# Taking every dummy matmul out of a six-stage transformer kernel

**Profiler page.** One profiled execution on the slowest core, in us unless ns is written; L12 is line 12 of the kernel. 1 busy time (PEld: TensorE's weight loads), 2 busy tenths in 40 slices (PEclk: granted clock), 3 DMA queues, 4 the chain that ended last, 5 costly groups with the idle time before them and its releaser, 6 DMA issues.

```text
span 300.1 us, 4049 instructions; the slowest of 8 cores (290.7 to 300.1 us)
## 1 busy us (share of the span) xinstructions
PE 270.1 (90%) x1480; PEld 210.0 (70%) x1480; DVE 182.9 (61%) x378; ACT 182.5 (61%) x290; POOL 134.5 (45%) x109
## 2 busy tenths in 40 slices
PE   5497999798999999899899998999599999899985
PEld 3385769565665656688697777888477877688864
DVE  3137256569766612466737875677666777757664
ACT  1499471373665677799800887888301649688850
POOL 4534602307512210865811299887611010088781
PEclk9999799769999999999957999999869999999996
DMA  6999040000000000000400034444100000444431
GB/s 119 277 330 312 22 97 12 0 0 1 0 2 2 0 2 0 0 2 1 91 17 0 0 66 107 99 111 115 31 1 0 2 0 16 100 105 111 113 82 38
DMA packets 8324, 17.90 MB, mean 60 GB/s; under 512 B 736, under 2 KB 2032, under 8 KB 8048
## 3 DMA queue, kind: packets, MB, share of 16 engines
q1 hardware_dynamic: 8304, 17.64, 23.0%
HBM read 7.94 MB, written 0.26 MB: 27 GB/s over the span
## 4 chain that ended last, share of the span: by engine, by line
PE 63%; ACT 13%; DVE 10%; DMA 5%; POOL 4%; issue 3%; SPq 1%; POOLq 1%; DVEq 0%; ACTq 0%
PE psum L195 5%; PE psum L199 5%; PE psum L196 5%; ACT ffn_g L373 5%; PE psum L272 5%; PE psum L263 5%; PE psum L137 4%; PE psum L781 4%; PE psum L264 4%; PE psum L746 4%; ACT ffn_gh L377 4%; PE psum L802 3%; POOL ffn_scaled L592 3%; DMA kept_L_w_raw<-in_L_w 3%; PE psum L298 2%
## 5 line engine op out<-in xcount | busy, mean ns | idle before, releaser
L498 DVE TENSOR_TENSOR ffn_gl<-ffn_g,ffn_gh 128x1024 fp32r<-128x1024 f32 x48 | 63.7, 1327 | 32.8 <-ACT ffn_gh L377 32.7
L373 ACT ACTIVATE ffn_g<-psum,small_s 128x512 f32<-128x512 f32 x96 | 62.3, 684 | 26.0 <-PE psum L199 25.9
L592 POOL TENSOR_TENSOR ffn_scaled<-ffn_scaled,ffn_scaled 128x512 f32<-128x512 f32 x28 | 53.4, 1909 | 36.0 <-DVE ffn_scaled L512 35.0
L377 ACT ACTIVATE ffn_gh<-ffn_g 128x1024 fp32r<-128x1024 f32 x48 | 50.9, 1060 | 1.5
L512 DVE TENSOR_TENSOR ffn_scaled<-psum,ffn_rep 128x512 f32<-128x512 f32 x36 | 24.9, 691 | 24.1 <-DMA ffn_rep<-cwt 11.6
L196 PE MATMUL psum<-xTh,kept_L_w_low 128*128 128x512 f32 x96 | 38.8, 404 | 0.0
L264 PE MATMUL psum<-ffn_gh,kept_L_w_low 128*128 128x512 f32 x84 | 33.2, 395 | 0.0
L1385 POOL TENSOR_TENSOR kept_L_w_low<-kept_L_w_raw,high_L_w 128x512 fp32r<-128x512 f32 x16 | 28.9, 1834 | 5.5 <-DVE cw L488 5.5
L892 ACT ACTIVATE probs_pT<-psum 128x512 f32<-128x512 f32 (+1 forms) x48 | 23.2, 528 | 12.7 <-PE psum L781 10.5
L949 DVE TENSOR_REDUCE neg_max<-psum 128x2 f32<-128x1024 f32 (+3 forms) x32 | 25.0, 820 | 9.6 <-PE psum L752 9.4
L131 POOL TENSOR_TENSOR ln_rstd<-ln_ve,neg_half 128x2 f32<-128x2 f32 x12 | 8.7, 724 | 44.6 <-DVE ln_ve L100 44.4
(11 more groups left out here) (194 smaller groups left out, 528.8 us busy)
## 6 DMA issues: line engine op xcount, KB each, us to landing
ffn_rep<-cwt SPq DMA_DIRECT2D x36, 256.0 KB
kept_L_w_raw<-in_L_w SPq DMA_DIRECT2D x2, 2048.0 KB, 15.6
kept_L_w_raw<-in_L_w SPq DMA_DIRECT2D x8, 256.0 KB, 8.3
cos_sin<-in_cos_sin SPq DMA_DIRECT2D x1, 512.0 KB, 18.9
kept_L_proj_raw<-in_L_proj SPq DMA_DIRECT2D x1, 320.0 KB, 18.2
X_s<-in_X SPq DMA_DIRECT2D x1, 256.0 KB, 3.2
kept_L_qkvo_raw<-in_L_qkvo SPq DMA_DIRECT2D x1, 256.0 KB, 7.7
out<-X_s SPq DMA_DIRECT2D x2, 128.0 KB, 1.9
```

What stands on the lines that cost most here:

```text
L373: a.activation(m.g[s % RING][:, k, :], H[n % HBANKS], ACT.Gelu, bias=w.b1[:, n:n + 1]).then_inc(sig["g_done"], 1)
L377: a.activation(m.gh[s % RING][:, :, :], m.g[s % RING][:, :, :], ACT.Copy).then_inc(sig["gh"], 1)
L498: v.tensor_tensor(m.gl[s % RING][:, :, :], m.g[s % RING][:, :, :], f32(m.gh[s % RING][:, :, :]), ALU.subtract).then_inc(sig["gl"], 1)
L592: g.tensor_tensor(now, now, last, ALU.add).then_inc(sig["summed"], 1)
```

**Old kernel.**

- time, median of 2 runs: 302.54 us (302.02 to 303.06)
- profiled execution: 301.92 us
- its span on the slowest core (core 4): 300.1 us
- spans of the 8 cores: 290.7 to 300.1 us
- dummy matmuls (L137): 160, 273 ns in the median, the first 2.9 us and the last 241.9 us into the span

**Task.**

```python
x = x + 0.5 * L0_ffn(layernorm(x))     # router with hidden layer, 4 experts of 128-512-128, all computed densely
x = x + L0_attn(layernorm(x))          # 16 heads of 8, causal
x = x + 0.5 * L0_ffn(layernorm(x))
x = x + 0.5 * L1_ffn(layernorm(x))     # 16 experts of 128-256-128, top 2, all computed densely
x = x + L1_attn(layernorm(x))          # one head of 128, rotary positions
x = x + 0.5 * L1_ffn(layernorm(x))
```

**Patch.** All calls of `keep_warm`, the helper itself and its constants go; nothing else moves.

```diff
-def keep_warm(t, m, bank, n):
-
-    for _ in range(n):
-        t.matmul(bank[:, 0:2 * P], m.ident_b[:, :], m.mask_b[:, :], start=True, stop=True)
...
     def average(g):
-        if g == GROUPS - 1:
-            keep_warm(t, m, m.bank[5], WARM_OUTPUT[0])
         t.wait_ge(sig["pv_out"], g + 1)
...
     def output():
-        keep_warm(t, m, m.bank[5], WARM_OUTPUT[1])
         t.wait_ge(sig["o"], GROUPS)
...
                 ins.then_inc(sig["o_turned"], 1)
-        keep_warm(t, m, m.bank[5], WARM_OUTPUT[2])
         for j in range(CH):
             t.wait_ge(sig["oh"], j // HT + 1)
...
     project_v()
-    keep_warm(t, m, out[0], WARM_SCORES)
...
-WARM = ((2, 14), (2, 24), (5, 24), (2, 24), (2, 24), (5, 24))
-WARM_OUTPUT, WARM_SCORES = (6, 6, 6), 8
...
             for k, (stage, run) in enumerate(STAGES):
-                keep_warm(t, m, m.bank[WARM[k][0]], WARM[k][1])
                 if k == 0:
```

**Outcome.** The edit cost 3.3% of the run time.

The kernel without dummies takes 310.01 us in the median (11 runs) against 302.71 us (10 runs). The ratio is 1.033, with a 95% interval of 1.027 to 1.039: slower.

The account below looks back on a forecast made before the run. TensorE was taken to bound most of the kernel, the layernorm the stage boundaries. Extra half clock cost 12.9 us, less 1.5 us freed: 11.4 us, about 314 us, rounded to 313, between 305 and 322.

Parts of the forecast that it names:

- Removal frees 1.5 us: At the stage boundaries, dummies hold TensorE past the last normalized tile: 1.05 us back at the fourth, 1.5 us in sum.
- 28 us more at half clock: Stages beginning at about 119, 160, 220 and 240 us: about 7 us of busy TensorE each at 0.50 clock.
- The first two stages were cold at their start already and add little.: Stages one and two: already at low clock when they begin, so removing their dummies adds little time.
- 0.46 us for each us at half clock: Price of half clock, from cores 4 and 1: 36.0 against 15.7 us at half clock, spans 9.4 us apart.
- The sum: Whole kernel: 28 x 0.46 is 12.9 us, less 1.5 us freed, or 11.4 us slower, about 314 us.
- the point: Whole kernel: 313 us, rounded from about 314 us for what stays hidden behind ScalarE.
- The other side: Stage boundaries: clock survives or soon recovers from 3 us gaps; 5 us or less extra half clock, about 303 us; within 2%: 26%.

**Why the prediction was right in its direction and its range, and which steps missed.**

**The main cause.** The change made the kernel slower through TensorE's clock. Without dummies TensorE idles 1.6 to 2.9 us at a time in front of stages two to six while the layernorm runs, and the granted clock stands at 0.50 (1.2 of 2.4 GHz) for the stage's first matmuls or falls to it a few us into them. A core spent 63.6 us at half clock (one minus its mean clock, times its span, over 0.5) instead of 26.3 us and took 305.8 us instead of 293.8 us in the mean; the kernel took 310.01 us instead of 302.71 us. With the 134 dummies ahead of the stages kept and the 26 inside the attentions out it took 301.18 us, as before (301.66 us); with the 26 kept and the 134 out, 308.70 us. With all 160 kept but cut from 256 to 16 columns it took 308.80 us, so the array's activity in the gap counts, not the instructions' presence. With only the 24 ahead of the fourth stage put back, that stage's length came back most of the way (60.8 us; 64.2 without, 59.4 before), while the others stayed long.

**Removal frees 1.5 us.** This was for dummies that hold TensorE when the normalized tiles are ready. It was right, and a little low. From the layernorm's first reciprocal root to the first copy of the turned tiles, the fifth and sixth stages went from 3.26 and 3.02 us to 1.99 and 2.36 us: 1.9 us. With 8 and 6 dummies fewer at these places, 1.5 us came back there with the clock as before; in the whole it is below what the runs can tell (ratio 0.9986, 0.992 to 1.005).

**28 us more at half clock, about 7 us in each of stages three to six.** Right in the sum: they went from 12.6 us (0.0 + 4.8 + 1.7 + 6.1) to 43.0 us (7.8 + 15.4 + 8.4 + 11.4), 30 us more. They lost 2.1, 4.8, 1.6 and 2.3 us, 10.8 us in all. Which stages would newly fall and which would only stay low longer came out in part. The fifth did stay low longer: on every core the clock had fallen already before, at an idle time of 2.28 us in the tail of the fourth stage, and the low stretch grew from 6.8 us to 10.2 or 13.7 us. The fourth did not: six of the eight cores began it at full clock with the dummies and lost it anew without them. The sixth lost it anew on every core, as forecast. At the third, four cores fell before its front, at the end of the first attention.

**"The first two stages were cold at their start already and add little."** This step failed for the second stage, which grew from 65.8 to 68.9 us, with 14.5 us at half clock instead of 2.0. It was read from the slowest core, which indeed was at 0.50 there, for 10 us; but in the same execution four of the eight cores had no half clock in that stage at all. With only that stage's 24 dummies out, every core had at least 6.7 us of it and took 67.1 us or more. The first stage added 0.6 us.

**0.46 us for each us at half clock.** Too dear. It came from two cores 9.4 us apart, and 1.5 us of those lay in the first stage (52.2 and 50.7 us), where both had the same half-clock time (3.1 and 3.0 us). Over 40 cores of the kernel before the price is 0.30; for the change itself it is (12.0 + 1.9) / 37.3 = 0.37, the freed 1.9 us added back. Part of the half-clock time is time in which TensorE waits anyway: after the change it was busy 0.09 and 1.38 of two windows of 2 us at 0.50 just ahead of the fifth stage.

"TensorE: Matmul & The Clock Gate" of the Trainium skill, under "Terms", gives the penalty as throttled time times (1 - K/N), which is a half; an estimate by that rule is 18.7 us for these 37.3 us. The runs show 12.0 us, or 13.9 with the freed 1.9 added back, and the measurement decides.

**The sum.** 28 x 0.46 - 1.5 = 11.4 us was near the change of a core's mean span, 12.0 us, through two errors that cancelled: more half-clock time (37.3 us) and a lower price (0.37). That the sum came so near is luck. The slowest core of each run, which sets the kernel's time, lost 10.8 us in the mean. The slowest core before was one that had lost its clock already (0.940, 36 us at half clock); in the profiled runs the slowest core's span rose by 8.4 us (300.1 to 308.5 us) and the fastest one's by 12.1 us (290.7 to 302.8 us). What hits every core costs the slowest one least here. So the kernel took 310.0 us, in the range of 305 to 322 and 3 us under the point.

**The other side**, that the clock survives gaps of 3 us between dense work, did not come true: in the profiled run every core's clock was lower after (0.885 to 0.912) than any core's before (0.940 to 0.974). It leaned on short gaps at 72 to 76 us that left the slowest core's clock at 1.00; in the same execution two other cores, 0 and 2, fell to 0.50 at about 74 us for 3.4 us.

**What to carry to other kernels.**

Before judging work that computes nothing, look at what it covers: find the gap behind it, the granted clock on both sides, and how long the clock stays low once it falls. Look for the moment of the fall too: it can lie at another gap, some us ahead of the one that is covered, as in the tail of the fourth stage here. Take the price of a low clock from many cores and runs of one kernel, not from two cores. For the time of the slowest core, ask whether that core already pays what the change makes all of them pay.

**What the runs showed of the hardware.**

- The granted clock had two levels only, 1.00 and 0.50, in all these traces, with fp32 and bf16 matmuls on all 8 cores.
- Executions of one kernel differ core by core in which gaps cost the clock. Ahead of the second stage, where TensorE is idle for up to 1.4 us at a time in spite of the dummies, four cores of the kernel before kept 1.00 all through, and three others had about 10 us at half clock.
- Short idle times inside or behind a feed-forward stage can go either way: on core 4 before, TensorE was busy 1.02 of 2.00 us at 180 us and the clock held; on core 0 after, it was busy 1.50 and 1.72 of two such windows from 42 us on, and the clock was at 0.75 in the next and at 0.50 in the one behind it.
- The first recorded change of the clock comes late. Matmuls of 512 columns started 0.43 us apart from 12.7 us on while the window said 1.00; later, at a recorded 1.00, they are 0.23 us apart, at a recorded 0.50 again 0.43. So the start was at the low level without a record of it.
- An idle time of 2.28 us in the tail of the fourth stage took all eight cores of the kernel before to 0.50, for 6.8 us. Without the 24 dummies that follow it, and with the layernorm's idle time of 2.2 to 2.9 us in their place, the low stretch there lasted 10.2 or 13.7 us.
- A dummy is worth the time for which it keeps the array at work: 24 of 256 columns took 2.6 us at full clock ahead of the sixth stage, and with them no core lost the clock at its front; with 16 columns they were over in under 0.8 us ahead of the fourth stage, and the kernel took 308.80 us instead of 301.66 us.
